# Order of the last statistics on VectorE and GpSimd, and the semaphores of two sets of loads, in a retention and mixture-of-experts layer

## The diff under test

Four edits. VectorE forms the four totals of late unit 0 before the shift of the last two groups and the rows that it normalises after that, instead of behind them; the statistics of these totals stay where they were. GpSimd computes the roots of both late units before it waits for the group stores and issues the eight late saves; before, the second root stood between the second and the third save. The first two loaded groups get a semaphore each, where they shared one; later pairs of groups still share one. The tables' chunks 1 to 3 share one semaphore, which VectorE waits for in full (six loads) at chunk 1.

```diff
-        rope_in = [sem(f"rope_in{c}") for c in range(NC)]
+        rope_in = [sem(f"rope_in{c}") for c in range(2)]
...
-                    sp.dma_start(t[:, c, :], rope[row][:, c, :]).then_inc(rope_in[c], 16)
+                    sp.dma_start(t[:, c, :], rope[row][:, c, :]).then_inc(rope_in[min(c, 1)], 16)
...
                 if first:
-                    dve.wait_ge(rope_in[m.c], 32)
+                    dve.wait_ge(rope_in[min(m.c, 1)], 32 if m.c == 0 else 32 * (NC - 1))
...
-        acc_in = [sem(f"acc_in{g}") for g in range(GROUPS // 2)]
+        acc_in = [sem(f"acc_in{g}") for g in range(GROUPS // 2 + 1)]
...
-                    .then_inc(acc_in[g // 2], 16)
+                    .then_inc(acc_in[min(g, g // 2 + 1)], 16)
...
-                dve.wait_ge(acc_in[g // 2], 32)
+                dve.wait_ge(acc_in[min(g, g // 2 + 1)], 16 if g < 2 else 32)
...
                             survey(slot - STAT_SLOT)
+                        if slot == STAT_SLOT + GROUPS:
+                            dve.wait_ge(late_in_done[0], 16 * UM)
+                            dve.wait_ge(scattered[0], 16 * UM * EARLY // 2)
+                            dve.wait_ge(s["fc2_done"], (UNITS - 1) * HB)
+                            for half in range(2):
+                                late_total(0, half)
                         at = slot - STAT_SLOT - 2
                         if at in range(0, GROUPS, 2):
                             shift(at // 2)
...
                         if slot == STAT_SLOT + GROUPS:
-                            dve.wait_ge(late_in_done[0], 16 * UM)
-                            dve.wait_ge(scattered[0], 16 * UM * EARLY // 2)
-                            dve.wait_ge(s["fc2_done"], (UNITS - 1) * HB)
-                            for half in range(2):
-                                late_total(0, half)
                             for half in range(2):
                                 late_survey(0, half)
...
             late_root(0)
+            late_root(1)
             hold(pool, s["gen_saved"], 16 * GROUPS, v["pool_held"])
             save_late(0, 0)
-            late_root(1)
             save_late(0, 1)
             save_late(1, 0)
             save_late(1, 1)
```

## The program it belongs to

```python
x = _layernorm(x + _L0_attn_ref(x, w_qkv, w_gated, w_proj, decay), axis=-1)
x = _layernorm(x + _L0_ffn_ref(x, gate_w, fc1_w, fc1_b, fc2_w, fc2_b), axis=-1)

# inside _L0_attn_ref: queries and keys are rotated
def apply(x, s):
    return x * dup(cos * s) + rot(x) * dup(sin * s)
...
# inside _L0_ffn_ref
disp = disp.at[flat_idx.reshape(-1)].add((xf[:, None, :] * w[:, :, None]).reshape(-1, Dm))
de = disp.reshape(E, cap, Dm)
h = jax.nn.relu(jnp.einsum('ecd,ehd->ech', de, fc1_w) + fc1_b)
eo = jnp.einsum('ech,ehd->ecd', h, fc2_w) + fc2_b
gathered = eo.reshape(E * cap, Dm)[flat_idx]
out = jnp.sum(gathered * (gates * w)[:, :, None], axis=1)
```

## Baseline

| | |
|---|---|
| median of 3 runs | 792.78 us (792.48 to 793.23) |
| the profiled execution's own time | 792.5 us |
| its span | 790.7 us |
| mean granted TensorE clock | 0.969 of full speed |
| busy: PE / DVE / ACT / POOL | 735.1 / 536.1 / 348.2 / 480.1 us |
| chain of waits between 735 and 791 us | passes through VectorE, GpSimd and DMA, not TensorE |

### Its profile

The page is one execution under the profiler, slowest core; times in us unless marked ns, Lnnn a source line. Parts: engine busy times, 40 slices in busy tenths (PEclk is TensorE's granted clock), DMA queues, the critical chain, the costliest instruction groups (busy, mean ns, idle before and its releaser), DMA issues.

```text
span 790.7 us, 16813 instructions
## 1 busy us (share of the span) xinstructions
PE 735.1 (93%) x5407; PEld 656.6 (83%) x5407; DVE 536.1 (68%) x1394; ACT 348.2 (44%) x723; POOL 480.1 (61%) x534
## 2 busy tenths in 40 slices
PE   4899999999999999996599999999999999999970
PEld 3788888888888888775589999999999999999960
DVE  7567778887878787887495664746556475663681
ACT  3443444444434444542153444435344353545582
POOL 4457778787878777766465434455444365544655
PEclk9999999999999999998599999999999999999995
DMA  7314442222212222411405242353523335222871
GB/s 221 129 36 90 105 96 68 68 67 64 62 54 58 62 67 60 129 60 55 174 15 164 40 141 47 52 160 54 141 40 112 80 53 159 41 39 43 238 246 62
DMA packets 56307, 72.10 MB, mean 91 GB/s; under 512 B 7870, under 2 KB 47550, under 8 KB 54336
## 3 DMA queue, kind: packets, MB, share of 16 engines
q1 hardware_dynamic: 41792, 53.60, 21.9%
q0 software_dynamic: 14464, 17.87, 12.9%
HBM read 49.24 MB, written 22.22 MB: 90 GB/s over the span
## 4 chain that ended last, share of the span: by engine, by line
PE 82%; DVE 5%; POOL 4%; issue 3%; DMA 3%; ACT 2%; SPq 0%; POOLq 0%; DVEq 0%; ACTq 0%
PE ps_h L1344 7%; PE ps_h L1345 7%; PE ps_h L1346 7%; PE ps_out L1344 7%; PE ps_out L1346 7%; PE ps_out L1345 7%; PE ps_o L565 6%; PE ps_mix L541 4%; PE ps_mix L543 3%; PE ps_mix L542 3%; PE ps_mix L681 2%; PE ps_t L598 2%; PE ps_o L571 2%; PE ps_y L541 2%; PE ps_y L543 2%
## 5 line engine op out<-in xcount | busy, mean ns | idle before, releaser
L1578 POOL DMA_INDIRECT acc_rows<-rows_out,acc_at_u x56 | 91.9, 1641 | 141.7 <-ACT rows_out L1309 128.9
L1285 ACT ACTIVATE hidden<-ps_h,b_all 128x512 f32<-128x512 f32 x128 | 87.4, 685 | 135.6 <-PE ps_h L1346 110.3
L1346 PE MATMUL ps_out<-w_hi,h_lo 128*128 128x256 f32 x512 | 144.2, 282 | 0.0
L1345 PE MATMUL ps_out<-w_lo,h_hi 128*128 128x256 f32 x512 | 144.2, 282 | 0.0
L1344 PE MATMUL ps_out<-w_hi,h_hi 128*128 128x256 f32 x512 | 143.9, 281 | 0.0
L1429 DVE CAST h_hi<-hidden 128x512 fp32r<-128x512 f32 x112 | 50.3, 449 | 113.7 <-ACT hidden L1285 113.2
L1344 PE MATMUL ps_h<-xg_hi,w_hi 128*128 128x512 f32 x256 | 103.4, 404 | 1.4 <-DVE xg_lo L1421 1.4
L1431 DVE TENSOR_TENSOR h_lo<-hidden,h_hi 128x512 fp32r<-128x512 f32 x128 | 89.1, 696 | 19.0 <-ACT hidden L1285 15.2
L1344 PEld LDWEIGHTS ps_out<-w_hi,h_hi 128*128 128x128 f32 x512 | 96.9, 189 | 5.8 <-DVE h_lo L1431 0.4
L1345 PE MATMUL ps_h<-xg_lo,w_hi 128*128 128x512 f32 x256 | 101.4, 396 | 0.0
L1345 PEld LDWEIGHTS ps_out<-w_lo,h_hi 128*128 128x128 f32 x512 | 96.8, 189 | 5.1
(11 more groups left out here) (212 smaller groups left out, 1720.3 us busy)
## 6 DMA issues: line engine op xcount, KB each, us to landing
landing<-in_w1T SPq DMA_DIRECT2D x7, 1024.0 KB
landing<-in_w SPq DMA_DIRECT2D x7, 1024.0 KB
xt_raw<-in_xT SPq DMA_DIRECT2D x32, 128.0 KB, 4.9
x_tok<-in_xk SPq DMA_DIRECT2D x32, 128.0 KB, 2.2
x_again<-in_xT SPq DMA_DIRECT2D x32, 128.0 KB
acc_rows<-x SPq DMA_DIRECT2D x32, 128.0 KB
x_rows<-x SPq DMA_DIRECT2D x32, 128.0 KB
acc_all<-acc_rows SPq DMA_DIRECT2D x8, 512.0 KB, 9.5
```

What stands on the lines that cost most here:

```text
L1285: act.activation(hidden[:, k % 2, :], ps_h[k % 2][:, :], ACT.Relu, bias=bias).then_inc(s["relu_done"], 1)
L1345: pe.matmul(out_, a_hi, b_lo, start=False, stop=False, skip_group_check=True)
L1346: return pe.matmul(out_, a_lo, b_hi, start=False, stop=last, skip_group_check=True)
L1578: pool.indirect_dma_start(acc_rows, bass.IndirectOffsetOnAxis(ap=acc_at_u[:, par, m:m + 1], axis=0), rows_out[:, par, m, :], None, compute ...
```

## Expected

TensorE was taken to bound most of the kernel, a VectorE and GpSimd chain its end. Earlier totals and shift put the last save at 783.3 instead of 785.63, 2.3 us counted as 2.2: 790.6 us, range 789.9 to 791.9.

## Timing with the edit

The kernel needs nearly the same time, 0.21% less.

| | before | changed |
|---|---|---|
| median, 20 runs each | 792.55 us | 790.79 us |
| ratio, with its 95% interval | | 0.9979 (0.9972 to 0.9986) |
| the profiled execution's own time | 792.5 us | 789.42 us |
| its span | 790.7 us | 787.6 us |
| busy: PE / DVE / ACT / POOL | 735.1 / 536.1 / 348.2 / 480.1 us | 732.8 / 536.9 / 348.4 / 479.9 us |

The change makes the kernel faster by 0.21%, which is 1.66 us of 792.55 (the two medians lie 1.76 us apart). The two traces differ by more, 3.1 us, and 1.31 us of that lies ahead of the part that was changed. ScalarE's last copy of a unit's input can serve as a mark for the start of the last stage: it begins at 737.41 before and at 736.10 after.

A forecast was written before the change was run, and what follows sets the result against it.

The forecast's parts named there:

- The totals: VectorE before the last shift: four totals, about 1.57 us, fit its 1.89 us idle gap; everything behind comes 1.57 us sooner.
- The order of the roots: GpSimd's late saves: both roots ahead leave the saves unbroken; alone this puts the last save at 785.3 instead of 785.63.
- 0.30 us from the end of the second root to the first save: GpSimd at the end: root ends at 774.15, first save starts at 774.45 after 0.30 us of issue.
- Seven steps from save to save: GpSimd's eight late saves: seven steps of 1.27 us each, 0.97 us plus 0.30 us of issue.
- 1.97 were forecast: VectorE's late statistics: unit 1's were to end at 772.05, where they had been ready at 774.02.
- The sum of 2.29 us less: Last save at 783.3 instead of 785.63: 2.3 us, counted as 2.2 because a first save may be longer.
- The separate semaphore: VectorE's first survey begins up to 1.25 us sooner; an estimated 0.4 us of that reaches the last shift.
- TensorE's hidden blocks: VectorE ahead of the last shift also waits for each hidden block, paced by TensorE; only 0.4 us reaches the shift.
- The danger named: First rotation of chunk 1: the last table load lands some 4 us after 25.71 and holds it, giving 794.6 us.

## Afterwards

### Why the prediction was right, and where its sum was off

The last stage ends with three steps in a row. The last shift is VectorE's part in the LayerNorm of the last two groups of accumulated rows, for which it needs a reciprocal root from GpSimd. Behind it come VectorE's statistics of the two late units, 0 and 1 (the last two units of expert slots), each of which needs a root on GpSimd too. The end is set by the eight saves, which GpSimd issues one after the other.

**The main cause.** VectorE had been idle for 1.89 us ahead of the last shift, waiting for GpSimd's root, and the four totals of the first late unit (the sums whose statistics come next) now run in that gap. This is 1.20 us of the 1.74 us that the last stage became shorter. With everything else of the change left in and the totals put back behind the shift, the last save started 48.05 us after the mark for the start of the last stage (ScalarE's last copy of a unit's input), against 46.48 in the changed kernel and 48.22 before, and the kernel took 1.0004 times as long as before (0.9989 to 1.0020, where the whole change has 0.9972 to 0.9986). With the totals alone moved, the distance from the last shift to the last save fell from 19.65 us to 18.45 us, against 18.44 in the whole change. The other 0.53 us are an earlier last shift, from the separate semaphore.

**The totals.** The prediction said that everything behind the shift on VectorE comes 1.57 us sooner. It did: unit 1's statistics end 6.47 us after the shift instead of 8.04. With the second root left among the saves only 1.20 of these arrive at the last save, because the first save then has to wait for the store of the last group. With both roots ahead all 1.57 arrive (20.01 to 18.44 us from the last shift to the last save), but this order costs 0.36 us by itself, so the sum is the same.

**The order of the roots.** The prediction gave the swap of the second root and the saves 0.3 us by itself (the last save at 785.3 instead of 785.63). This step failed, in its sign too. With the totals still behind the shift, both roots ahead of the saves cost 0.36 us; the two terms of the next paragraph, 0.51 and 0.18 us, turn the forecast gain into a loss of that size. With the totals ahead, the swap is worth 0.01 us (18.45 with the second root among the saves, 18.44 with it ahead). The pause that the second root makes among the saves is as long as the wait that comes in its place: with the root among them, the first save starts 6.97 us after the last shift and the last one 11.48 us later; with the root ahead, it is 9.37 and 9.07 us.

**The mis-sized terms.** The prediction took 0.30 us from the end of the second root to the first save, the idle time between two saves in a row. It was 0.81 us: the first save behind a root doesn't start as soon as one behind another save. Whether the root's operations or the semaphore waits between take the time was not tried. The trace of the kernel before showed it, with 0.64 us of idle time ahead of the third save, at 779.14, although ScalarE had finished the rows of unit 0 by 774.64. Timeline of ScalarE, then of GpSimd:

```profile
772.57 2.07 ACT L1315 ACTIVATE rows_out<-rows_out,lshift,lrstd 128x256 f32<-128x256 f32 x4 [3.33 <-POOL lshift L1605]
```

```profile
779.14 1.07 POOL L1613 DMA_INDIRECT out<-rows_out,out_at  x1 [0.64 <-ACT rows_out L1315]
```

Seven steps from save to save were taken at 1.27 us, 8.89 in all, and were 9.07, mostly because the first took 1.40. Against this, unit 1's statistics came 2.10 us sooner where 1.97 were forecast. The sum of 2.29 us less (cut to 2.2 in the forecast, for a longer first save) thus became 1.74 in the trace: 2.29 + 0.13 - 0.51 - 0.18 = 1.73. The timed difference is 1.66 us, 0.21% (0.14 to 0.28%), against the forecast 0.28%; the median of 790.79 us lies 0.2 us from the predicted 790.6. That closeness is in part luck: the forecast started from 792.78, the median of three runs, and the kernel before came out at 792.55 in 20, which made good 0.23 of the 0.44 us by which the 2.2 exceed the 1.76 between the medians.

**The separate semaphore.** A survey is VectorE's statistics of one loaded group; with a semaphore of its own for the first group, the first survey need not wait for the second load. The estimate was that 0.4 us of the earlier first survey reach the last shift. It was 0.53 us in the two traces of before and after. How much it is depends on how late the second group's load lands: with one semaphore for both groups the survey waited 1.25, 1.61 and 1.72 us in three traces, and the last shift stood 28.57, 28.96 and 29.06 us from the mark. That is 27.32 to 27.35 us and the wait on top. With two semaphores and no wait for a load it stood at 28.04 in two traces, so the first 0.7 us of a wait are made good and the rest arrives in full. The prediction had argued that VectorE waits for TensorE's hidden blocks anyway, and so it does: in the changed kernel it is idle 0.48 us ahead of each of the next two blocks, and in the kernel before not at all. The gain is not safe: in a third trace with two semaphores a later survey waited 0.35 us for the load of its groups, and the last shift stood at 28.51, almost where it was before. These are single traces, so the size is less sure than the sign.

**The tables.** The danger named was that VectorE's first rotation of chunk 1, near the kernel's start, waits for the tables of chunks 2 and 3, now that they share a semaphore with those of chunk 1. In the changed kernel's trace it does not: the rotation at 24.68 us follows TensorE. But the margin is nearly used up. In one run with the shared table semaphore, that of the kernel with the second root put back among the saves, VectorE waited for the last table load: TensorE was done at 24.12 (its last matmul began at 23.73 and took 0.39), and the rotation began at 24.46. In the traces where TensorE released it, the rotation began about 0.04 us after the last matmul, so this load held VectorE for about 0.3 us:

```profile
24.46 0.69 DVE L791 TENSOR_TENSOR rot_a<-ps_qk,cos_t 128x512 f32<-128x512 f32 x1 [2.37 <-DMA sin_t<-in_rope]
```

Whether the 0.3 us reach the end was not tried.

**What stays open.** With the second root among the saves, the first save waits for the last group's store; with it ahead, it waits for unit 1's statistics. The two orders end within 0.01 us of each other. Which would win if one of these waits became shorter was not tried.

### What to carry to other kernels

An engine's wait in program order is a slot: work whose inputs have long been ready fits into it for nothing as long as it ends with the wait (here the totals ended at 764.14 and the wait at 764.11), and that was worth 1.20 us, the largest part of the gain. Moving the pause of a serial issuer from the middle of its row to the front gains nothing if what it must then wait for ends as late; add up both orders to the last issue before choosing, with the idle time ahead of an issue behind the engine's other work (0.64 to 0.81 us here) kept apart from that behind another issue (0.30 us). When a change is worth 0.2% and runs spread by as much, distances in the trace that start inside the changed stage tell more than the times.

### What the runs showed of the hardware beyond that

**GpSimd's small operations slow down beside one VectorE instruction and not beside another.** The root of two groups is an add and a power on 128x8 elements. In the changed kernel's timeline of GpSimd the add takes 0.24 us and the power 2.18; before, it was 0.79 and 1.67. In both, the longer one is that which ran beside VectorE's split of a hidden block (`h_lo`, 0.69 us, from 761.88 after and 763.41 before):

```profile
761.60 0.24 POOL L1594 TENSOR_SCALAR fvar<-fmean 128x8 f32<-128x8 f32 x1 [1.29 <-DVE fmean L1469]
761.93 2.18 POOL L1596 TENSOR_TENSOR frstd<-fvar,minus_half 128x8 f32<-128x8 f32 x1
```

```profile
763.40 0.79 POOL L1593 TENSOR_SCALAR fvar<-fmean 128x8 f32<-128x8 f32 x1 [1.26 <-DVE fmean L1469]
764.28 1.67 POOL L1595 TENSOR_TENSOR frstd<-fvar,minus_half 128x8 f32<-128x8 f32 x1
```

The split costs GpSimd about 0.5 us whichever operation it meets, so add and power together last 2.5 us either way. The totals cost it nothing: with the totals alone moved, they ran from 763.62 to 765.27, over most of a power that began at 763.89 and took 1.67 us. The Trainium skill, page "SBUF — State Buffer", section "Who interferes with whom", says that a VectorE instruction with two inputs in SBUF contends with GpSimd instructions that read SBUF, and that one with at most one such input, outside certain fast modes, does not. The traces agree: the split reads two tiles in SBUF, the total reads one there, apart from a column of factors, and one in PSUM.

**The first matmuls run at half speed for a time that differs from run to run.** The 1.31 us between the two traces ahead of the last stage come mostly from here; at the rotation of chunk 1 the changed kernel is already 1.03 us ahead. Timeline of TensorE, before and after:

```profile
18.14 0.63 PE L543 MATMUL ps_mix<-w_hi,xt_lo 128*128 128x512 f32 x1
18.56 0.63 PE L541 MATMUL ps_mix<-w_hi,xt_hi 128*128 128x512 f32 x1
```

```profile
17.39 0.39 PE L543 MATMUL ps_mix<-w_hi,xt_lo 128*128 128x512 f32 x1
17.61 0.40 PE L541 MATMUL ps_mix<-w_hi,xt_hi 128*128 128x512 f32 x1
```

The same matmuls start 0.42 us apart in one and 0.22 us apart in the other. TensorE had done the same work in both: after a wait of 1.57 and 1.56 us it had been busy from 13.34 and 13.40. It isn't the change: with the totals alone moved the faster pace came as early, by 17.8, and with all of the change but the separate semaphore it came late, after 20, as before. The profile's granted clock reads 1.00 for this stretch in both traces, so the level shows here only in the matmuls' spacing: 512 columns in 0.42 us are 1.2 GHz, the lower of the two levels. A third trace, with all of the change but the totals put back behind the shift, ties the two together: after a wait of 2.88 us TensorE's matmuls came 0.23 us apart at 14.7 and mostly 0.42 to 0.43 us apart from 15.2 to 18.2, and the granted clock reads 0.50 from 16 to 18. The Trainium skill, page "TensorE: Matmul & The Clock Gate", Part 1, names these two levels, 1.2 and 2.4 GHz, and says that the moment of the switch varies from run to run. These traces agree: the wide spacing was over at 17.4 us in one and lasted to 19.8 in the other.
